# Recurrent attention layer on 8 cores: the sigmoid gate kept on chip, and the reciprocals moved to earlier places in ScalarE's order

## The chip, the cores and the metric

The kernel is one program on all eight cores of one Trainium2 chip (two dies of four cores). Each core takes one quarter of the tokens of one of the two batches: 1024 tokens of its own, and the 128 tokens before them as a run-up. The cores exchange nothing. The metric is the device time of the slowest core in microseconds (us), and less is better. Engines: PE is TensorE (matmuls), ACT is ScalarE, DVE is VectorE, POOL is GpSimd, SP is SyncE; "ACTq" and the like are the instructions that an engine's queue issues, such as DMAs.

## The reference

```
prev = concatenate([x[:, 1:2], x[:, :-1]], axis=1); xx = prev - x
xk, xv, xr, xg = x + xx*tm_k, x + xx*tm_v, x + xx*tm_r, x + xx*tm_g
r, k, v = xr @ Wr.T, xk @ Wk.T, xv @ Wv.T
g = sigmoid(xg @ Wg.T);  w = exp(-exp(time_decay))
# scan over time, per channel, a and b start at 0
out = (a + exp(u)*exp(k)*v) / (b + exp(u)*exp(k))
a, b = w*a + exp(k)*v, w*b + exp(k)
o = (sigmoid(r) * wkv * g) @ Wo.T
s = layernorm(o)*ln_g + ln_b;  y = x + s * silu(ffn(x))
```

All of this acts on x after a layer norm (the last `x +` takes the raw input). There are 2048 channels, 4096 tokens and two batches. The ffn has weights rounded to three values.

## The kernel before, in words

Everything is held with channels on the partitions, in 16 blocks of 128 channels. The program runs through blocks one after another, with a barrier of all engines between them: the layer norm of x and the four mixed inputs (written to device memory as `sxk`, `sxv`, `sxr`, `sxg`); the projections k, v and ffn (exp(k) is written to `sek`, v to `svd`); then the block that the change touches, here called the recurrent block; then the statistics of o and the final pass, which writes y.

The recurrent block has three phases on PE, 96 groups in all. A group is one output block of 128 channels by 512 tokens, and takes 16 matmuls (L1007) into one of eight PSUM banks. Groups 0 to 31 are r (phase R, `Wr`), 32 to 63 are g (phase G, `Wg`), 64 to 95 are o (phase O, `Wo`). Eight groups share one slab of weights: a slab is 16 tiles of 128x512 float32, which SP loads into two staging buffers `rgo_mw` (L839), and ACT casts to bf16 (L824) into one of two slab buffers `rgo_wbf`. There are 12 slabs, numbered 0 to 11. ACT casts slab s at group 8(s-1) of its order, once the slab two before it has been read; slabs 0 and 1 are cast at the start.

ACT also evicts every group from PSUM: sigmoid into `sr_sb` in R (L967), sigmoid into `rgo_sg` in G (L974), copy into `sr_sb` in O (L983). PE may be at most eight groups ahead of ACT's evictions, since there are eight banks. In G, each eviction is followed by a drain and a store of the tile to device memory, `ssg` (L978), and the tile's buffer (there are two) is taken again only after its store has landed.

Beside this runs the recurrence, in nine pieces of 128 tokens called lanes, 0 to 8 (lane 0 is the run-up). For each lane POOL loads exp(k) and v, 1 MB each, into the only buffers `r_ekb` and `r_vkb` (L853, L856), which it may do once the lane before has been finished. DVE multiplies them (L873), scans them (L879, L883), and adds the current token's part (L896, L900): this is the lane's core. ACT turns the denominator into its reciprocal, by Ln and Exp (L958, L960), called the reciprocal here. DVE multiplies numerator and reciprocal into `wkv_sb` (L921), which ends the lane. Then come the multiply with sigmoid(r), one lane at a time after phase R (L927), and the one with g (L933), one lane at a time after phase G: for it POOL loads the lane's slice of `ssg` back, channel-major, into `rgo_sgl` (L865). Phase O on PE waits for the last of these.

Where ACT does a lane's reciprocal is set by `SR[l]`, the group before whose eviction it stands, and where DVE does its parts by `PC`, `PQ`, `PSR` and `PGM`. An engine does its instructions in the order written. ACT's order at a group is: casts due there, reciprocal due there, eviction. `NG` is 96, `NR` 32, `NRG` 64 and `NL` 8, so that `alpha` is 7 and `SR` is 7, 14, ... 56 for lanes 1 to 8.

Of the kernel before, what the change touches and what calls it, by code (L numbers as in the profile page):

```python
# [23 lines left out]
def build_nc(C, T_OWN, LANE):  # L24
# [29 lines left out]
    ssg = nc.dram_tensor("ssg", [CH, 128, T_OWN], BF16).ap()  # L54
# [658 lines left out]
    with contextlib.ExitStack() as es:  # L713
# [51 lines left out]
        alpha = max(1, (NRG - 1) // (NL + 1))  # L765
        PC, SR, PQ = {0: 0}, {}, {}
        for l in range(1, NL + 1):
            PC[l] = 1 if l == 1 else PQ[l - 1]
            SR[l] = min(alpha * l, NRG - 1)
            PQ[l] = min(max(PC[l] + 1, SR[l] + 1), NG)  # L770
        prevpos = 0
        PSR, PGM = {}, {}
        for l in range(1, NL + 1):
            p1 = max(NR + 1, PQ[l] + 1, prevpos)
            PSR[l] = min(p1, NG)
            p2 = max(NRG + 1, PSR[l] + 1)
            PGM[l] = min(p2, NG)
            prevpos = p1
# [128 lines left out]
        def _(e):  # L907
# [3 lines left out]
            for g in range(NG + 1):  # L911
                for jj in v_casts_at.get(g, []):
                    emit_cast(e, jj)
                for kind, l in v_lane_at.get(g, []):
                    sl_ = slice((l - 1) * LANE, l * LANE)
# [14 lines left out]
                    else:  # L930
                        e.wait_ge(sem["st%d" % (l % 2)], st_sg[l])
                        e.drain()
                        inc(e.tensor_tensor(wkv_sb[:, :, sl_],  # L933
                                            wkv_sb[:, :, sl_],
                                            sgl[l % 2][:, :, :], OP.mult),
                            "sv")

        @blk.scalar
        def _(e):
# [3 lines left out]
            sgcnt = [b["sg0"], b["sg1"]]  # L943
            for g in range(NG):
# [299 lines left out]
```

## Time and profile before

| what | us |
|---|---|
| median of 2 runs | 1580.93 |
| the two runs | 1565.83 and 1596.03 |
| the profiled execution | 1562.74 |
| its span, slowest core (core 5) | 1561.2 |
| spans of all cores | 1534.2 to 1561.2 |
| recurrent block on core 5, from its first DMA to the last eviction | 774.0 to 1415.1 |

The profile shows one execution on the slowest core. The span runs from its first to its last instruction; the time of that execution is 1.5 us more. All moments below are us from the start of the span on core 5, unless another core is named.

### The profile page before, as it was taken

The numbers are of one execution on the slowest core, as the hardware profiler recorded it, in microseconds if no ns is written. First come the engines' busy times: TensorE is split into PE (matmuls) and PEld (weight loads), VectorE is DVE, ScalarE is ACT, GpSimd is POOL, SyncE is SP. The second block draws the span as 40 slices with busy tenths as digits, with TensorE's granted clock in tenths as the row PEclk, the third lists the DMA queues.
The fourth block names the chain that finished last, engine by engine and source line by source line (L and its number), as shares of the span: only waits on it lengthen the run. The fifth ranks groups of instructions, "written<-read, shape, count | busy, mean of one in ns | idle before, by whom it ended". The sixth has DMA issues, their size and how long they took to land. (4 is left out here: it accounts for less than half of the span.)

```text
span 1561.2 us, 12173 instructions; the slowest of 8 cores (1534.2 to 1561.2 us)
## 1 busy us (share of the span) xinstructions
PE 826.0 (53%) x3834; PEld 362.2 (23%) x3834; DVE 595.1 (38%) x969; ACT 473.5 (30%) x628; POOL 118.5 (8%) x190
## 2 busy tenths in 40 slices
PE   3532210068755699999506755519567009986200
PEld 0110000034322355544202322204223004332000
DVE  0159998010000106671035066635663420000497
ACT  4532222112121121222112444334334422337321
POOL 0012222000000000111100000000000020000010
PEclk9655555589977899999857877859788559999555
DMA  4458888753555635761184434564444381420287
GB/s 116 128 141 251 260 268 244 200 178 123 156 165 147 215 122 177 214 187 51 53 253 118 128 107 136 156 210 132 129 142 144 106 205 35 129 57 1 71 244 223
DMA packets 89216, 238.93 MB, mean 153 GB/s; under 512 B 11840, under 2 KB 15936, under 8 KB 89152
## 3 DMA queue, kind: packets, MB, share of 16 engines
q1 hardware_dynamic: 54432, 139.57, 33.1%
q0 software_dynamic: 20896, 76.56, 14.5%
q10 hardware_dynamic: 13824, 22.03, 4.5%
q8 instruction: 31, 0.51, 0.1%
q14 instruction: 33, 0.27, 0.1%
HBM read 180.44 MB, written 53.48 MB: 150 GB/s over the span
## 5 line engine op out<-in xcount | busy, mean ns | idle before, releaser
L1007 PE MATMUL rgo_ps<-mov_rg,rgo_wbf 128*128 128x512 bf16 x1024 | 237.3, 396 | 210.0 <-ACT rgo_wbf L824 68.4
L393 PE MATMUL g1ps<-mov_kv,g1wbf 128*128 128x512 bf16 (+1 forms) x1536 | 262.0, 336 | 118.3 <-DMA mov_kv<-sxk 46.2
L824 ACT ACTIVATE rgo_wbf<-rgo_mw 128x512 bf16<-128x512 f32 x192 | 119.6, 629 | 311.4 <-DMA rgo_mw<-wr 114.1
L393 PEld LDWEIGHTS g1ps<-mov_kv,g1wbf 128*128 128x128 bf16 x1536 | 133.2, 101 | 246.9 <-issue 132.0
L1007 PEld LDWEIGHTS rgo_ps<-mov_rg,rgo_wbf 128*128 128x128 bf16 x1024 | 103.0, 101 | 344.3 <-issue 234.0
L1007 PE MATMUL rgo_ps<-wkv_sb,rgo_wbf 128*128 128x512 bf16 x512 | 115.7, 390 | 86.5 <-DVE wkv_sb L933 78.7
L257 DVE CAST g1wbf<-g1mwstg 128x1024 bf16<-128x1024 f32 x24 | 16.7, 694 | 255.8 <-PE g1ps L393 95.6
L393 PE MATMUL g1ps<-xn_sb,g1wbf 128*128 128x512 bf16 x512 | 110.8, 379 | 1.5 <-DVE g1wbf L254 1.5
L321 ACT ACTIVATE g1row<-g1ps 128x512 f32<-128x512 f32 (+1 forms) x96 | 44.7, 492 | 147.0 <-PE g1ps L393 133.2
L1007 PEld LDWEIGHTS rgo_ps<-wkv_sb,rgo_wbf 128*128 128x128 bf16 x512 | 51.1, 100 | 151.1 <-issue 94.1
L561 PE MATMUL ps_sc<-fs_a,ones 128*1 128x512 f16 x64 | 32.3, 609 | 90.2 <-ACT fs_a L606 90.1
L873 DVE TENSOR_TENSOR r_vkb<-r_ekb,r_vkb 128x2048 f32<-128x2048 f32 x9 | 20.6, 2293 | 138.1 <-DMA r_vkb<-svd 138.1
L259 ACT ACTIVATE g1wbf<-g1mwstg 128x1024 bf16<-128x1024 f32 x24 | 25.4, 1056 | 132.6 <-DMA g1mwstg<-wv 78.2
L393 PEld LDWEIGHTS g1ps<-xn_sb,g1wbf 128*128 128x128 bf16 x512 | 50.0, 98 | 61.9 <-issue 2.0
L1072 DVE TENSOR_SCALAR stm<-qs 1x512 f32<-1x512 f32 x2 | 1.3, 674 | 158.1 <-PE qs L1063 158.1
L606 ACT ACTIVATE fs_a<-g1mwstg 128x1024 f16<-128x1024 f32 x32 | 33.7, 1057 | 87.3 <-DMA g1mwstg<-wf 83.2
L921 DVE TENSOR_TENSOR wkv_sb<-r_vkb,r_ekb 128x2048 bf16<-128x2048 f32 x8 | 18.3, 2292 | 99.1 <-ACT r_ekb L960 99.1
L879 DVE TENSOR_TENSOR_SCAN za<-w_rep,carry_a,r_vkb 128x128 f32<-128x128 f32 x144 | 55.0, 459 | 0.0
L883 DVE TENSOR_TENSOR_SCAN zb<-w_rep,carry_b,r_ekb 128x128 f32<-128x128 f32 x144 | 54.8, 458 | 0.0
L249 DVE TENSOR_SCALAR g1mwm<-g1mwstg,thr_sb 128x1024 f32<-128x1024 f32 x32 | 24.2, 756 | 79.0 <-PE g1ps L393 49.5
L328 ACT ACTIVATE g1g2s<-g1ps,v_bfv,scale_sb 128x512 bf16<-128x512 f32 x32 | 24.9, 777 | 83.3 <-PE g1ps L393 83.3
L503 PE MATMUL ps<-xh,ones 128*1 128x512 f16 (+1 forms) x48 | 23.9, 498 | 38.4 <-ACT xq L490 38.4
(120 smaller groups left out, 864.4 us busy)
## 6 DMA issues: line engine op xcount, KB each, us to landing
g1mwstg<-wf SPq DMA_DIRECT2D x64, 512.0 KB, 5.1
g1mwstg<-wk SPq DMA_DIRECT2D x32, 512.0 KB, 6.1
g1mwstg<-wv SPq DMA_DIRECT2D x32, 512.0 KB, 4.9
rgo_mw<-wr SPq DMA_DIRECT2D x64, 256.0 KB, 3.7
rgo_mw<-wg SPq DMA_DIRECT2D x64, 256.0 KB, 3.3
rgo_mw<-wo SPq DMA_DIRECT2D x64, 256.0 KB, 3.3
xstg<-x SPq DMA_DIRECT2D x16, 576.5 KB, 4.0
sek<-g1row POOLq DMA_DIRECT2D x16, 576.0 KB, 3.1
```

The lines of the kernel that those rows point to most:

```text
L249: e.tensor_single_scalar(mwm2[jj % 2][:, :], mwstg[jj % 2][:, :], thr_sb[:, :], OP.is_gt)
L259: e.activation(dstsl, mwstg[jj % 2][:, :], AF.Copy).then_inc(sem["scs"], 1)
L321: inc(e.activation(rowst[ro % 2][:, t0:t1], bank[:, :t1 - t0], fn), "sev")
L328: inc(e.activation(g2st[gk % 2][:, :t1 - t0], bank[:, :t1 - t0], AF.Silu, bias=s["bias_vec"][:, ocg:ocg + 1], scale=scale_sb[:, 0:1]), "sev")
L393: mm = e.matmul(bank[:, :t1 - t0], wbf[hh % 2][:, ic, oc * 128:(oc + 1) * 128], s["mov"][:, ic, t0:t1], start=(ic == 0), stop=(ic == CH - 1))
L503: e.matmul(ps1[j][:, :t1 - t0], ones16[:, :], xh16[:, ci, t0:t1], start=(ci == 0), stop=(ci == CH - 1))
L561: mm = e.matmul(ps_sc[:, :q1 - q0], ones16[:, :], habs[sl_ % 2][:, q0:q1], start=(sl_ == 0 and j == 0), stop=(sl_ == NSL - 1 and j == len( ...
L606: inc(e.activation(habs[sl_ % 2][:, :], g1mwstg[sl_ % 2][:, :], AF.Abs), "scv")
L824: e.activation(wbf[ss % 2][:, ic, :], mwstg[jj % 2][:, :], AF.Copy).then_inc(sem["scs"], 1)
L879: e.tensor_tensor_scan(za[:, ci, 1:1 + LANE], w_rep[:, ci, :], vkb[:, ci, :], carry_a[:, ci:ci + 1], OP.mult, OP.add)
L883: e.tensor_tensor_scan(zb[:, ci, 1:1 + LANE], w_rep[:, ci, :], ekb[:, ci, :], carry_b[:, ci:ci + 1], OP.mult, OP.add)
L1007: mm = e.matmul(bank[:, :t1 - t0], wbf[ss % 2][:, ic, oc * 128:(oc + 1) * 128], phs[p]["mov"][:, ic, t0:t1], start=(ic == 0), stop=(ic == ...
```

## The change

The tile of sigmoid(g) no longer goes to device memory and back. There are six buffers `rgo_sg` instead of two, and DVE multiplies each tile (128x512) straight into `wkv_sb` after ACT has written it; ACT waits for the multiply six tiles back before it takes a buffer again. The store, its drain, the eight loads and `rgo_sgl` go. Besides, `SR[l]` becomes 2l, so the reciprocals stand at groups 2, 4, ... 16, and DVE's positions follow: all cores come before phase G, the multiplies with sigmoid(r) stand at 33 to 40.

```diff
+        NSG = 6
         sgst = [ec(nc.sbuf_tensor("rgo_sg%d" % i, [128, 512], BF16))
-                for i in range(2)]
-        sgl = [ec(nc.sbuf_tensor("rgo_sgl%d" % i, [128, CH, LANE], BF16))
-               for i in range(2)]
+                for i in range(NSG)]
...
-        alpha = max(1, (NRG - 1) // (NL + 1))
...
-            SR[l] = min(alpha * l, NRG - 1)
+            SR[l] = min(2 * l, NG - 1)
             PQ[l] = min(max(PC[l] + 1, SR[l] + 1), NG)
...
-            p1 = max(NR + 1, PQ[l] + 1, prevpos)
-            PSR[l] = min(p1, NG)
-            p2 = max(NRG + 1, PSR[l] + 1)
-            PGM[l] = min(p2, NG)
-            prevpos = p1
+            PSR[l] = min(max(NR + l, PQ[l] + 1, prevpos + 1), NG)
+            prevpos = PSR[l]
...
+        gpos = 0
+        for k in range(NGp):
+            _p, sl_g, oc_g, tj_g = g_info(NR + k)
+            t1k = TC_OWN[tj_g][1]
+            Lk = (t1k + LANE - 1) // LANE
+            gpos = min(max(gpos, NR + k + 1, PSR[Lk]), NG)
+            v_lane_at.setdefault(gpos, []).append(("gmul", k))
...
-            e.wait_ge(sem["sg0"], b["sg0"] + 16 * ((NGp + 1) // 2))
-            e.wait_ge(sem["sg1"], b["sg1"] + 16 * (NGp // 2))
-            for l in range(1, NL + 1):
-                if l >= 3:
-                    e.wait_ge(sem["sv"], b["sv"] + svord[("gm", l - 2)])
-                sl_ = slice((l - 1) * LANE, l * LANE)
-                e.dma_start(sgl[l % 2][:, :, :],
-                            ssg[:, :, sl_].transpose([1, 0, 2])
-                            ).then_inc(sem["st%d" % (l % 2)], 16)
...
+                    if kind == "gmul":
...
+                        e.wait_ge(sem["sev"], b["sev"] + NR + l + 1)
+                        e.drain()
+                        inc(e.tensor_tensor(wkv_sb[:, ocg_k, t0k:t1k],
+                                            wkv_sb[:, ocg_k, t0k:t1k],
+                                            sgst[l % NSG][:, :t1k - t0k],
+                                            OP.mult), "sv")
+                        continue
...
                 elif p == 1:
                     k = g - NR
-                    if k >= 2:
-                        sgp = "sg%d" % (k % 2)
-                        e.wait_ge(sem[sgp], sgcnt[k % 2])
-                    inc(e.activation(sgst[k % 2][:, :t1 - t0],
+                    if k >= NSG:
+                        e.wait_ge(sem["sv"],
+                                  b["sv"] + svord[("gmul", k - NSG)])
+                    inc(e.activation(sgst[k % NSG][:, :t1 - t0],
                                      bank[:, :t1 - t0], AF.Sigmoid), "sev")
-                    e.drain()
-                    sgp = "sg%d" % (k % 2)
-                    e.dma_start(ssg[ocg, :, t0:t1], sgst[k % 2][:, :t1 - t0]
-                                ).then_inc(sem[sgp], 16)
```

On ACT, at the first slab of phase R, before: the last cast of slab 1 (L824), evictions (L967), the reciprocal of lane 1 (L958, L960), and the first casts of slab 2.

```order
L824 ACTIVATE rgo_wbf<-rgo_mw 128x512 [waits sw1]
L967 ACTIVATE sr_sb<-rgo_ps 128x512 [waits smm] x7
L958 ACTIVATE r_ekb<-r_ekb 128x2048 [waits sden]
L960 ACTIVATE r_ekb<-r_ekb 128x2048
L967 ACTIVATE sr_sb<-rgo_ps 128x512 [waits smm]
L824 ACTIVATE rgo_wbf<-rgo_mw 128x512 [waits smm,sw0]
L824 ACTIVATE rgo_wbf<-rgo_mw 128x512 [waits smm,sw1]
```

And the same place in the changed program, where the casts are L820, the evictions L957 and the reciprocals L948 and L950.

```order
L820 ACTIVATE rgo_wbf<-rgo_mw 128x512 [waits sw1]
L957 ACTIVATE sr_sb<-rgo_ps 128x512 [waits smm] x2
L948 ACTIVATE r_ekb<-r_ekb 128x2048 [waits sden]
L950 ACTIVATE r_ekb<-r_ekb 128x2048
L957 ACTIVATE sr_sb<-rgo_ps 128x512 [waits smm] x2
L948 ACTIVATE r_ekb<-r_ekb 128x2048 [waits sden]
L950 ACTIVATE r_ekb<-r_ekb 128x2048
L957 ACTIVATE sr_sb<-rgo_ps 128x512 [waits smm] x2
L948 ACTIVATE r_ekb<-r_ekb 128x2048 [waits sden]
L950 ACTIVATE r_ekb<-r_ekb 128x2048
L957 ACTIVATE sr_sb<-rgo_ps 128x512 [waits smm] x2
L820 ACTIVATE rgo_wbf<-rgo_mw 128x512 [waits smm,sw0]
```

Three reciprocals, those of lanes 1 to 3, now stand between the two sets of casts, two evictions apart, where one stood before. Lanes 4 to 7 follow in the same way after the casts of slab 2, and lane 8 stands right behind the casts of slab 3.

On DVE, from the end of the last lane's core to phase O, before: L900 ends the core, L921 ends a lane, L927 multiplies with sigmoid(r), L933 with g.

```order
L900 SCALAR_TENSOR_TENSOR r_ekb<-r_ekb,eu_sb,zb 128x128 x16
L927 TENSOR_TENSOR wkv_sb<-wkv_sb,sr_sb 128x16x128 [waits sev]
L921 TENSOR_TENSOR wkv_sb<-r_vkb,r_ekb 128x16x128 [waits srd]
L927 TENSOR_TENSOR wkv_sb<-wkv_sb,sr_sb 128x16x128 [waits sev]
L933 TENSOR_TENSOR wkv_sb<-wkv_sb,rgo_sgl 128x16x128 [waits st1]
L933 TENSOR_TENSOR wkv_sb<-wkv_sb,rgo_sgl 128x16x128 [waits st0]
```

And in the changed program, with L887, L919, L925 and the new L908.

```order
L887 SCALAR_TENSOR_TENSOR r_ekb<-r_ekb,eu_sb,zb 128x128 x16
L919 TENSOR_TENSOR wkv_sb<-r_vkb,r_ekb 128x16x128 [waits srd]
L925 TENSOR_TENSOR wkv_sb<-wkv_sb,sr_sb 128x16x128 [waits sev] x4
L908 TENSOR_TENSOR wkv_sb<-wkv_sb,rgo_sg 128x512 [waits sev]
L925 TENSOR_TENSOR wkv_sb<-wkv_sb,sr_sb 128x16x128 [waits sev] x4
L908 TENSOR_TENSOR wkv_sb<-wkv_sb,rgo_sg 128x512 [waits sev] x31
```

All eight multiplies with sigmoid(r) now stand behind the last lane, and 32 multiplies of 128x512 take the place of the eight that waited for a load (st0, st1); they wait for ACT's evictions (sev) alone.

## Rows read from the trace of the kernel before

**Rows 1.** The page: its first line, and part 5, the costliest groups

```profile
span 1561.2 us, 12173 instructions; the slowest of 8 cores (1534.2 to 1561.2 us)
...
L1007 PE MATMUL rgo_ps<-mov_rg,rgo_wbf 128*128 128x512 bf16 x1024 | 237.3, 396 | 210.0 <-ACT rgo_wbf L824 68.4
...
L824 ACT ACTIVATE rgo_wbf<-rgo_mw 128x512 bf16<-128x512 f32 x192 | 119.6, 629 | 311.4 <-DMA rgo_mw<-wr 114.1
```

**Rows 2.** Waits, 770 to 1300 us: who waited for whom, total, times, longest

```profile
DVE r_vkb L873 <- DMA r_vkb<-svd: 138.1, 9, 19.9
...
DVE wkv_sb L921 <- ACT r_ekb L960: 99.1, 8, 33.2
...
PE rgo_ps L1007 <- DVE wkv_sb L933: 78.7, 1, 78.7
...
ACT rgo_sg L974 <- DMA ssg<-rgo_sg: 27.9, 16, 6.5
```

**Rows 3.** Timeline of ACT, end of slab 0: start, duration, instruction

```profile
872.04 3.51 ACT L967 ACTIVATE sr_sb<-rgo_ps 128x512 bf16<-128x512 f32 x7
875.57 1.28 ACT L958 ACT_TABLE_LOAD   x1
876.86 1.91 ACT L958 ACTIVATE r_ekb<-r_ekb 128x2048 f32<-128x2048 f32 x1
878.84 1.91 ACT L960 ACTIVATE r_ekb<-r_ekb 128x2048 f32<-128x2048 f32 x1
880.77 1.28 ACT L967 ACT_TABLE_LOAD   x1
```

**Rows 4.** Timeline of DVE: end of lane 2, lane 3, start of lane 7

```profile
928.48 2.29 DVE L921 TENSOR_TENSOR wkv_sb<-r_vkb,r_ekb 128x2048 bf16<-128x2048 f32 x1 [6.20 <-ACT r_ekb L960]
945.05 2.29 DVE L873 TENSOR_TENSOR r_vkb<-r_ekb,r_vkb 128x2048 f32<-128x2048 f32 x1 [14.27 <-DMA r_vkb<-svd]
...
964.15 4.28 DVE L900 SCALAR_TENSOR_TENSOR r_ekb<-r_ekb,eu_sb,zb 128x128 f32<-128x128 f32 x16
974.38 2.29 DVE L921 TENSOR_TENSOR wkv_sb<-r_vkb,r_ekb 128x2048 bf16<-128x2048 f32 x1 [5.96 <-ACT r_ekb L960]
...
1147.67 2.29 DVE L873 TENSOR_TENSOR r_vkb<-r_ekb,r_vkb 128x2048 f32<-128x2048 f32 x1 [12.02 <-DMA r_vkb<-svd]
```

**Rows 5.** The tile r_vkb: its loads, from issue to landing

```profile
DMA to landing us min/median/max: 10.2/13.0/18.2
```

**Rows 6.** Timeline of ACT, from phase R to phase G

```profile
976.99 1.16 ACT L824 ACTIVATE rgo_wbf<-rgo_mw 128x512 bf16<-128x512 f32 x2
...
1013.37 2.04 ACT L967 ACTIVATE sr_sb<-rgo_ps 128x512 bf16<-128x512 f32 x4
...
1023.37 0.62 ACT L967 ACTIVATE sr_sb<-rgo_ps 128x512 bf16<-128x512 f32 x1
...
1070.20 0.58 ACT L974 ACTIVATE rgo_sg<-rgo_ps 128x512 bf16<-128x512 f32 x1
```

**Rows 7.** Timeline of PE: starts of phases G and O, last slab

```profile
1049.20 58.13 PE L1007 MATMUL rgo_ps<-mov_rg,rgo_wbf 128*128 128x512 bf16 x256 [51.45 <-DMA mov_rg<-sxg]
...
1290.93 56.75 PE L1007 MATMUL rgo_ps<-wkv_sb,rgo_wbf 128*128 128x512 bf16 x256 [78.70 <-DVE wkv_sb L933]
...
1384.96 29.47 PE L1007 MATMUL rgo_ps<-wkv_sb,rgo_wbf 128*128 128x512 bf16 x128 [4.20 <-ACT sr_sb L983]
```

**Rows 8.** Timeline of ACT, phase O

```profile
1350.57 4.00 ACT L983 ACTIVATE sr_sb<-rgo_ps 128x512 bf16<-128x512 f32 x8
1354.39 1.21 ACT L824 ACTIVATE rgo_wbf<-rgo_mw 128x512 bf16<-128x512 f32 x2
...
1384.24 4.00 ACT L983 ACTIVATE sr_sb<-rgo_ps 128x512 bf16<-128x512 f32 x8
...
1414.53 0.60 ACT L983 ACTIVATE sr_sb<-rgo_ps 128x512 bf16<-128x512 f32 x1 [2.86 <-PE rgo_ps L1007]
```

**Rows 9.** Line L933, the multiply with g: ns min, median, max; first and last start

```profile
L933 DVE TENSOR_TENSOR wkv_sb<-wkv_sb,rgo_sgl x8: 1224/1226/1226, 1259.1 to 1289.3; 128x2048 bf16<-128x2048 bf16 x8
```

More of the change, by code:

```diff
@@ L53, in build_nc @@
     sg2 = nc.dram_tensor("sg2", [CH, 128, T_OWN], BF16).ap()
-    ssg = nc.dram_tensor("ssg", [CH, 128, T_OWN], BF16).ap()
     es0 = contextlib.ExitStack()
@@ L768, in build_nc @@
             PC[l] = 1 if l == 1 else PQ[l - 1]
-            SR[l] = min(alpha * l, NRG - 1)
+            SR[l] = min(2 * l, NG - 1)
             PQ[l] = min(max(PC[l] + 1, SR[l] + 1), NG)
+        PSR = {}
         prevpos = 0
-        PSR, PGM = {}, {}
         for l in range(1, NL + 1):
-            p1 = max(NR + 1, PQ[l] + 1, prevpos)
-            PSR[l] = min(p1, NG)
-            p2 = max(NRG + 1, PSR[l] + 1)
-            PGM[l] = min(p2, NG)
-            prevpos = p1
+            PSR[l] = min(max(NR + l, PQ[l] + 1, prevpos + 1), NG)
+            prevpos = PSR[l]
         v_lane_at = {}
@@ L808, in build_nc @@
             st_lane[l] = sttot[l % 2]
-        st_sg = {}
-        for l in range(1, NL + 1):
-            sttot[l % 2] += 16
-            st_sg[l] = sttot[l % 2]
         cnt["st0"], cnt["st1"] = sttot[0], sttot[1]
@@ L858, in _ @@
                             ).then_inc(sem[stp], 16)
-            e.wait_ge(sem["sg0"], b["sg0"] + 16 * ((NGp + 1) // 2))
-            e.wait_ge(sem["sg1"], b["sg1"] + 16 * (NGp // 2))
-            for l in range(1, NL + 1):
-                if l >= 3:
-                    e.wait_ge(sem["sv"], b["sv"] + svord[("gm", l - 2)])
-                sl_ = slice((l - 1) * LANE, l * LANE)
-                e.dma_start(sgl[l % 2][:, :, :],
-                            ssg[:, :, sl_].transpose([1, 0, 2])
-                            ).then_inc(sem["st%d" % (l % 2)], 16)
         def lane_core(e, l):
@@ L914, in _ @@
                 for kind, l in v_lane_at.get(g, []):
+                    if kind == "gmul":
+                        _p, sl_g, oc_g, tj_g = g_info(NR + l)
+                        t0k, t1k = TC_OWN[tj_g]
+                        ocg_k = sl_g * OSL + oc_g
+                        e.wait_ge(sem["sev"], b["sev"] + NR + l + 1)
[5 more added lines that the diff above has]
+                        continue
                     sl_ = slice((l - 1) * LANE, l * LANE)
@@ L929, in _ @@
                                             sr_sb[:, :, sl_], OP.mult), "sv")
-                    else:
-                        e.wait_ge(sem["st%d" % (l % 2)], st_sg[l])
-                        e.drain()
[L933 to L936, printed above, removed]
         @blk.scalar
@@ L942, in _ @@
                 recip_at.setdefault(SR[l], []).append(l)
-            sgcnt = [b["sg0"], b["sg1"]]
             for g in range(NG):
@@ L970, in _ @@
                     k = g - NR
-                    if k >= 2:
-                        sgp = "sg%d" % (k % 2)
-                        e.wait_ge(sem[sgp], sgcnt[k % 2])
-                    inc(e.activation(sgst[k % 2][:, :t1 - t0],
+                    if k >= NSG:
+                        e.wait_ge(sem["sv"],
+                                  b["sv"] + svord[("gmul", k - NSG)])
+                    inc(e.activation(sgst[k % NSG][:, :t1 - t0],
                                      bank[:, :t1 - t0], AF.Sigmoid), "sev")
-                    e.drain()
-                    sgp = "sg%d" % (k % 2)
-                    e.dma_start(ssg[ocg, :, t0:t1], sgst[k % 2][:, :t1 - t0]
-                                ).then_inc(sem[sgp], 16)
-                    sgcnt[k % 2] += 16
-                    cnt[sgp] += 16
                 else:
```

1 line of the change is left out of this document (removed).

## The prediction

> **What bounds the kernel now.** I read the page first, then who waited for whom in the recurrent block, then the timelines of ACT, DVE and PE there. The changed code runs only between 774 and 1415 us, so only that stretch can gain or lose. The page [rows 1] shows PE's r and g matmuls busy for 237.3 us with 210.0 us of idle time between them, and ACT's 192 weight casts at 629 ns with 311.4 us of idle time in front. Neither engine is full; they hand work to each other.
>
> The loop that sets the pace is ACT's. Per slab it casts 16 tiles, each when its load has landed (from 976.99 to 1013.37 us, 36.4 us) [rows 6], does one lane's reciprocal, and evicts eight groups, 3.51 us for seven, 0.5 each [rows 3]. PE needs 29.47 us for a slab [rows 7] and waits for those evictions. Where no lane's load runs beside the casts, they take 1354.39 to 1384.24, 29.85 us, and a slab's period is 1350.57 to 1384.24, 33.7 us [rows 8].
>
> Beside this runs the chain of lanes, which has its own floor, since `r_ekb` and `r_vkb` are single buffers. Lane 3 shows it [rows 4]: lane 2 ends at 928.48 + 2.29 = 930.77; the loads make DVE wait 14.27 us to 945.05; the core ends at 964.15 + 4.28 = 968.43, which is 23.4 us; the reciprocal follows; L921 starts at 974.38 and ends at 976.67. That is 45.9 us from lane to lane, nearly the 46 to 47 us of ACT's loop. Before, one reciprocal per seven groups arrives about when its lane is ready: DVE waits for ACT 99.1 us in all (8 times, 33.2 of it once) and 138.1 us for loads [rows 2].
>
> At the end of phase G, PE waits 78.7 us for the last multiply with g [rows 2], and ACT loses 27.9 us in that phase waiting for the stores of its tiles.
>
> **The change part by part.** The order of ACT puts the reciprocals of lanes 2 to 8 two groups apart. Two evictions are 1 us of work; the lane needs more than 40. ACT is in order, so at each reciprocal it stands still until DVE has finished that lane's core. Queued behind it are the evictions, for which PE waits as soon as its eight banks are full, and the casts of slabs 2 and 3, for which SP's loads wait. So until lane 8's reciprocal the block goes at the pace of the lanes, and only 16 groups are evicted in that time.
>
> Length of that stretch. Lane 1 loses five evictions ahead of its reciprocal (5 x 0.5 = 2.5 us), which then ends at 878.84 + 1.91 - 2.5 = 878.25, and lane 1 ends at 880.7. One lane then costs load wait + 23.4 core + reciprocal + 2.3 for L921. The reciprocal, when ACT stands waiting for it, is a table load, Ln and Exp: from 875.57 to 880.75, 5.2 us [rows 3], and with 0.3 us of hand-over 5.5. For the load wait I take 12.5 us where the weights stand still (ACT casts nothing): lane 7 before loaded while ACT was evicting, and waited 12.02 [rows 4]. The bounds are 10.2, the shortest landing of such a load [rows 5], and 15, a little over the 14.27 that a load beside casts took. Unloaded lanes then cost 12.5 + 23.4 + 5.5 + 2.3 = 43.7 us, and there are five of them (2, 3, 5, 6, 7). Lanes 4 and 8 load beside the casts of slabs 2 and 3: 15 + 31.2 = 46.2 us. Their casts (two evictions with a table load, 2.4, and 36.4) end 38.8 us after the reciprocal before, the core 2.3 + 15 + 23.4 = 40.7 us after it, so the core is last. The sum is 5 x 43.7 + 2 x 46.2 = 310.9 us, lane 8 ends at 1191.6, and its reciprocal at 1189.2. With both bounds on five lanes the sum moves by -12 to +13 us.
>
> The Trainium skill, ScalarE: Activation LUTs, section "What ACT_TABLE_LOAD costs", puts a switch of tables at about 2.66 us, load and drain, where the row shows 1.28 us and Ln 0.01 us behind it [rows 3]. By the Trainium skill each of seven lanes would cost 1.4 us more, and the sum be 9.7 us longer; the sum goes by the row.
>
> The rest of phase R. ACT loads its table and evicts groups 16 to 23 (1.3 + 4.0, to 1194.5), casts slab 4 with no lane beside it (29.85, to 1224.4), and evicts groups 24 to 31 (4.0, to 1228.4); PE had slab 3 done by 1221. Before, that eviction ended at 1023.37 + 0.62 = 1024.0 [rows 6]. So phase R ends 204.4 us later.
>
> The Trainium skill, DMA: Bandwidth & Descriptors, section "Issuing engines are not separate DMA queues", says that loads issued by different engines share the same 16 DMA engines. The rows agree: casts take 36.4 us beside a lane's load and 29.85 without, a lane's load 14.27 beside casts and 12.02 without [rows 4, 6, 8]. If they were separate, all of these would be equal and phases G and O would gain 6.5 us less per slab.
>
> Phases G and O. The g inputs replace the r inputs, as before: PE started 1049.20 - 1024.0 = 25.2 us after the last eviction [rows 6, 7], with a lane's 2 MB beside it. That load is gone; I take 22 us, bounds 18 and 25.2. PE then needs 29.6 for slab 4, so ACT has evicted it at 1280.6 (its casts are done at 1228.4 + 46.2 = 1274.6 at the latest, by 1070.20 - 1024.0). Then every slab costs 29.85 + 4.0: slabs 5, 6 and 7 are evicted, with the casts of 6, 7 and 8 before them, at 1314.5, 1348.4 and 1382.3. No reciprocal, store or store's wait is left there. The multiplies with sigmoid(r) (eight of 1.2 us) run while PE waits for inputs. Those with g are a quarter of L933's 1.226 us [rows 9], 0.31 to at most 1.23 us each, beside ACT with six buffers; I cost them at 0.6 us once, for the last. At 1.23 ACT would wait for two per slab, some 2 us, 8 in all.
>
> So PE starts phase O at 1383 without the 78.7 us wait. But that wait had hidden the casts of slab 9, which now stand open: casts to 1412.2, and PE's slab 8 ends at 1412.5. Evictions 4.1, casts of slab 10 29.85, evictions 4.0, casts of slab 11 29.85: 1480.4. From there 1414.53 + 0.60 - 1384.24 = 30.9 us [rows 8]: the last eviction ends at 1511.3. Before, it ended at 1415.1. From the end of R this is 282.9 us against 391.1, so G and O gain 108.2 us of the 204.4 that R loses.
>
> Sum: +96.2 us. The profiled execution has a span of 1561.2 and 1.5 us around it, so 1562.7 + 96.2 = 1658.9. The median of the runs shown is 1.2% above that execution, by which it would be 1677; the lower of the two runs is at 1565.8. I take 1665.
>
> **The rivals.** A, the lanes do not hold ACT up. If each reciprocal found its core finished, R would be ACT's own work: from 872.0, eight evictions and three reciprocals with two table loads each (4.0 + 3 x 6.5), casts 36.4, 4.0 + 4 x 6.5, casts 36.4, 4.0 + 6.5, casts 29.85, 4.0: 1043, and the block ends at 1326. The run would take 1473, faster. It wins from the point where the seven lane steps sum to under 310.9 - 96.2 = 214.7, 30.7 us each. Core, reciprocal and L921 alone are 31.2. For it speaks that DVE waited for ACT in every lane before; against it, that in lanes 2 and 3 this was about 6 us, which is the reciprocal itself [rows 4].
>
> B, the casts keep the 36.4 us even with the lanes gone, since other cores load too: seven slabs x 6.5 = 45 us more, 1704 by the execution. Against it stands the period of 33.7 in phase O, where all cores did the same [rows 8].
>
> C, PE's slow start counts. PE is left with two groups per lane, and its idle stretches before cost it something: the first 256 matmuls of phase O took 56.75 us, against 29.47 for 128 after a gap of 4.2 [rows 7]. That is no more than 1.5 us per start, and 9 slabs would make 14: 1673. In the lanes' stretch two groups fit in 43.7 us at any rate seen.
>
> D, the gain in G and O is larger and R's loss smaller (a lane step near 36 us, from loads of 5 us), which ends near 1600, within 2%. No load here landed in under 10.2 us [rows 5].
>
> **How the numbers follow.** Forecast 0.72, with C inside it; its own range is 1635 to 1700, from the bounds above (-12 and +13 for loads, -4 and +3 for the g inputs, +8 for multiplies, +14 for C) and the 1.2% between execution and median. B 0.12, something longer still 0.04, between forecast and D 0.06, D 0.04, A 0.02. The range takes in B in part: 1630 to 1710. A measurement of this kernel tells about 2% from no change. Faster 0.02, within 2% 0.04, slower 0.94.
>
> **What would show it.** Right: POOL's loads of lanes 2 to 8 come 43 to 47 us apart; ACT sits idle some 30 us before each Ln of lanes 2, 3, 5, 6 and 7; PE runs two groups per lane until about 1190; phase G starts near 1250; slab periods of 33 to 35 us after it; no wait of PE at the start of phase O; the last eviction near 1511. Wrong: lane steps under 40 us, or evictions in G that wait for L908, or casts that still take 36 us behind lane 8. The forecast fails as a whole if ACT's Ln of lane 2 starts within a few us of lane 1's.

## The result, and the profile after

| | before | after |
|---|---|---|
| median, us | 1563.0 (10 runs) | 1651.15 (11 runs) |
| all runs, us | 1547.53 to 1604.38 | 1641.99 to 1663.23 |
| ratio | | 1.0599, 95% interval 1.0553 to 1.0645 |
| span of the slowest core, profiled | 1561.2 (core 5) | 1644.2 (core 2) |
| recurrent block on that core | 641.1 | 738.0 |

The changed kernel is 6.0% slower. The ratio is taken over the executions in which no die ran slow, the medians over all that are listed, so the two do not divide exactly. The forecast was 1665 us; its sum was 96.2 us on 1562.7, which is 6.2%. The recurrent block starts at 759.94 us on the core of the profile after, against 774.03 before. The blocks ahead of it vary between cores (746.3 to 774.0 us over the eight cores before), so the stages are compared by their lengths. The table gives them from the starts and ends of ACT's evictions in the two traces. These are the slowest core of each; as the mean of all eight cores the block takes 642.3 us before and 733.0 after, 90.7 more.

| stage of the block, us | before | forecast | after |
|---|---|---|---|
| start to last eviction of R | 250.0 | 454.4 | 451.6 |
| within it, lane 1's reciprocal to lane 8's | | 310.9 | 304.9 |
| phase G, to its last eviction | 225.6 | 153.9 | 153.9 |
| phase O, to its last eviction | 165.6 | 129.0 | 132.6 |
| sum, before rounding | 641.1 | 737.3 | 738.0 |

The page after, its first line and its costliest groups in the block (line numbers of the changed kernel: L991 matmuls, L820 casts, L948 the Ln of a reciprocal, L908 the new multiplies):

```profile
span 1644.2 us, 12161 instructions; the slowest of 8 cores (1619.4 to 1644.2 us)
...
L991 PE MATMUL rgo_ps<-mov_rg,rgo_wbf 128*128 128x512 bf16 x1024 | 245.9, 406 | 358.6 <-ACT sr_sb L957 252.2
...
L820 ACT ACTIVATE rgo_wbf<-rgo_mw 128x512 bf16<-128x512 f32 x192 | 120.0, 633 | 297.2 <-DMA rgo_mw<-wr 115.6
...
L908 DVE TENSOR_TENSOR wkv_sb<-wkv_sb,rgo_sg 128x512 bf16<-128x512 bf16 x32 | 13.6, 425 | 130.5 <-ACT rgo_sg L964 128.0
...
L948 ACT ACT_TABLE_LOAD x8 | 10.3, 1283 | 177.5 <-DVE r_ekb L887 177.5
```

Against [rows 1], PE's r and g matmuls are as busy as before (245.9 us against 237.3), but the idle time between them has grown from 210.0 to 358.6 us, and what ended most of it is an eviction (L957). The table load in front of Ln, which waited for nothing worth a line before, now has 177.5 us of idle time before it, ended by DVE's L887, the last step of a lane's core. ACT stands still there. The new multiplies take 425 ns each, where the forecast had bounds of 0.31 and 1.23 us.

Who waited for whom after, from 770 to 1480 us (total, times, longest):

```profile
PE rgo_ps L991 <- ACT sr_sb L957: 252.2, 8, 36.8
ACT L948 <- DVE r_ekb L887: 177.5, 6, 35.6
...
DVE r_vkb L860 <- DMA r_vkb<-svd: 121.0, 9, 19.7
...
PE rgo_ps L991 <- DMA mov_rg<-sxg: 24.3, 1, 24.3
PE rgo_ps L991 <- ACT rgo_sg L964: 14.4, 2, 10.8
...
ACT rgo_sg L964 <- DVE wkv_sb L908: 3.5, 1, 3.5
```

The 78.7 us of PE before phase O and the 27.9 us of ACT for its stores [rows 2] are gone. In their place PE waits 252.2 us for evictions of phase R in eight pieces, and ACT 177.5 us for DVE in six: 34.8 to 35.6 us at each of lanes 2, 3, 5, 6 and 7, and 1.4 at lane 8. Lane 4 is not among them, since ACT's casts of slab 2 ended after its core. That is the chain PE, ACT, DVE, load: the engine that one row waits for is the one that waits in the next.

ACT's timeline, at lane 2's reciprocal, at lane 8's, and at the first slab of phase G:

```profile
860.96 1.91 ACT L948 ACTIVATE r_ekb<-r_ekb 128x2048 f32<-128x2048 f32 x1
...
902.60 1.28 ACT L948 ACT_TABLE_LOAD   x1 [35.35 <-DVE r_ekb L887]
903.89 1.91 ACT L948 ACTIVATE r_ekb<-r_ekb 128x2048 f32<-128x2048 f32 x1
905.87 1.91 ACT L950 ACTIVATE r_ekb<-r_ekb 128x2048 f32<-128x2048 f32 x1
...
1164.60 1.28 ACT L948 ACT_TABLE_LOAD   x1 [1.42 <-DVE r_ekb L887]
...
1171.10 4.03 ACT L957 ACTIVATE sr_sb<-rgo_ps 128x512 bf16<-128x512 f32 x8
...
1253.77 3.51 ACT L964 ACTIVATE rgo_sg<-rgo_ps 128x512 bf16<-128x512 f32 x7
1260.80 0.60 ACT L964 ACTIVATE rgo_sg<-rgo_ps 128x512 bf16<-128x512 f32 x1 [3.53 <-DVE wkv_sb L908]
```

And DVE's, lanes 1 and 2, then the start of lane 4:

```profile
865.01 2.29 DVE L919 TENSOR_TENSOR wkv_sb<-r_vkb,r_ekb 128x2048 bf16<-128x2048 f32 x1 [31.62 <-ACT r_ekb L950]
879.14 2.29 DVE L860 TENSOR_TENSOR r_vkb<-r_ekb,r_vkb 128x2048 f32<-128x2048 f32 x1 [11.84 <-DMA r_vkb<-svd]
...
898.23 4.29 DVE L887 SCALAR_TENSOR_TENSOR r_ekb<-r_ekb,eu_sb,zb 128x128 f32<-128x128 f32 x16
907.94 2.29 DVE L919 TENSOR_TENSOR wkv_sb<-r_vkb,r_ekb 128x2048 bf16<-128x2048 f32 x1 [5.42 <-ACT r_ekb L950]
...
967.07 2.29 DVE L860 TENSOR_TENSOR r_vkb<-r_ekb,r_vkb 128x2048 f32<-128x2048 f32 x1 [14.16 <-DMA r_vkb<-svd]
```

One lane step, from 865.01 to 907.94, is 42.9 us, in the parts that the forecast used: 2.29 for L919, 11.84 of waiting for the load, 23.38 of core (879.14 to 898.23 + 4.29), and 5.42 until L919 may start. ACT's table load starts 0.08 us after the core ends. Lane 4's load ran beside the casts of slab 2, and its wait is 14.16. On all eight cores the stretch from lane 1's reciprocal to lane 8's takes 304.9 to 307.5 us.

PE's timeline, start of the lanes' stretch, one of its steps, slab 3, phase G, phase O:

```profile
859.30 16.69 PE L991 MATMUL rgo_ps<-mov_rg,rgo_wbf 128*128 128x512 bf16 x64 [10.35 <-ACT sr_sb L957]
909.84 8.43 PE L991 MATMUL rgo_ps<-mov_rg,rgo_wbf 128*128 128x512 bf16 x32 [33.84 <-ACT sr_sb L957]
...
1171.84 29.56 PE L991 MATMUL rgo_ps<-mov_rg,rgo_wbf 128*128 128x512 bf16 x128 [35.79 <-ACT sr_sb L957]
1225.68 57.56 PE L991 MATMUL rgo_ps<-mov_rg,rgo_wbf 128*128 128x512 bf16 x256 [24.29 <-DMA mov_rg<-sxg]
...
1366.57 29.47 PE L991 MATMUL rgo_ps<-wkv_sb,rgo_wbf 128*128 128x512 bf16 x128 [11.23 <-ACT rgo_wbf L820]
1396.70 27.79 PE L991 MATMUL rgo_ps<-wkv_sb,rgo_wbf 128*128 128x512 bf16 x128 [0.66 <-ACT sr_sb L967]
```

PE does 32 matmuls, two groups, per lane step, after 33 to 37 us of waiting. Its granted clock over 900 to 1160 us, in which it is busy for 54 of 260 us, is 0.61 of full speed on average, so it is at the 1.2 GHz level for most of that stretch. Over 880 to 1024 before (busy for 83 of 144 us) it was 0.80, and over 1300 to 1500 after (170 of 200 us), where slabs follow each other, it is 0.93. In slab 3, after 35.79 us of idle time, 128 matmuls took 29.56 us, as the last slab before did [rows 7]. The 32 matmuls of a step took 8.4 to 9.8 us of its 42 to 46, and PE waited 32 us or more behind each of them. So the lower clock is an effect of the waiting here, not its cause.

### The profile page after: what moved, and what is told of

Read it like the earlier page. It is cut to its first block and busy times, and to the rows that moved or that the text cites. A ratio compares the mean times of both kernels' runs of the same rounds, so it can differ in the third digit from the quotient of the medians.

```text
span 1644.2 us, 12161 instructions; the slowest of 8 cores (1619.4 to 1644.2 us)
## 1 busy us (share of the span) xinstructions
PE 836.0 (51%) x3834; PEld 364.1 (22%) x3834; DVE 598.7 (36%) x993; ACT 469.5 (29%) x628; POOL 110.8 (7%) x182
## 3 DMA queue, kind: packets, MB, share of 16 engines
q0 software_dynamic: 19744, 72.36, 12.5%
## 5 line engine op out<-in xcount | busy, mean ns | idle before, releaser
L991 PE MATMUL rgo_ps<-mov_rg,rgo_wbf 128*128 128x512 bf16 x1024 | 245.9, 406 | 358.6 <-ACT sr_sb L957 252.2
L991 PEld LDWEIGHTS rgo_ps<-mov_rg,rgo_wbf 128*128 128x128 bf16 x1024 | 104.8, 103 | 499.7 <-issue 395.0
L820 ACT ACTIVATE rgo_wbf<-rgo_mw 128x512 bf16<-128x512 f32 x192 | 120.0, 633 | 297.2 <-DMA rgo_mw<-wr 115.6
L991 PE MATMUL rgo_ps<-wkv_sb,rgo_wbf 128*128 128x512 bf16 x512 | 118.6, 397 | 23.4 <-ACT sr_sb L967 12.1
L991 PEld LDWEIGHTS rgo_ps<-wkv_sb,rgo_wbf 128*128 128x128 bf16 x512 | 51.7, 101 | 90.3 <-issue 35.0
L908 DVE TENSOR_TENSOR wkv_sb<-wkv_sb,rgo_sg 128x512 bf16<-128x512 bf16 x32 | 13.6, 425 | 130.5 <-ACT rgo_sg L964 128.0
L948 ACT ACT_TABLE_LOAD x8 | 10.3, 1283 | 177.5 <-DVE r_ekb L887 177.5
```

What stands on the lines that cost most here:

```text
L820: e.activation(wbf[ss % 2][:, ic, :], mwstg[jj % 2][:, :], AF.Copy).then_inc(sem["scs"], 1)
L991: mm = e.matmul(bank[:, :t1 - t0], wbf[ss % 2][:, ic, oc * 128:(oc + 1) * 128], phs[p]["mov"][:, ic, t0:t1], start=(ic == 0), stop=(ic == ...
```

## The experiments

Each kernel below ran beside the kernel before on the same chip; ratios are to that, with 95% intervals. The experiments ran in three sets, on three chips, so between sets the ratios are to be compared and not the medians. The lengths of stages are read as in the table above, each on the slowest core of its profile; line numbers are those of each kernel's own program.

**One part of the change alone: the move without the new gate.** The kernel before, with the reciprocals at 2l; sigmoid(g) still goes through device memory.

```diff
-            SR[l] = min(alpha * l, NRG - 1)
+            SR[l] = min(2 * l, NRG - 1)
```

> The kernel before with only SR[l] = min(2l, NRG - 1); the store of sigmoid(g), its loads and the lane-wise multiply stay. Theory: phase R gets about 200 us longer as in the changed kernel, phase G loses its reciprocals, but each eviction with its store takes 1.2 us instead of 0.5 and the wait before phase O stays: about 56 us over the changed kernel, 1705 us (1690 to 1725). Rival 2 (the tile-wise multiply costs, the move does not): near the kernel before, 1550 to 1600. Rival 3 (the store path costs nothing once the reciprocals are gone): as the changed kernel, 1640 to 1665.

Measured: 1725.9 us, ratio 1.108 (1.0986 to 1.1174). The block takes 804.5 us, 163.4 more than before; up to the last eviction of R it takes 450.7, as in the changed kernel (451.6). The changed kernel is 66.4 us faster than this in the block. So the two edits pull against each other: the move costs about 163 us and the gate on chip wins about 66 behind it, and 97 remain. Phase G and the start of phase O in this kernel (waits and PE's timeline):

```profile
ACT rgo_sg L974 <- DMA ssg<-rgo_sg: 23.6, 19, 2.8
...
1343.20 30.68 PE L1007 MATMUL rgo_ps<-mov_rg,rgo_wbf 128*128 128x512 bf16 x128 [13.32 <-ACT rgo_sg L974]
1439.84 57.78 PE L1007 MATMUL rgo_ps<-wkv_sb,rgo_wbf 128*128 128x512 bf16 x256 [65.95 <-ACT rgo_wbf L824]
```

The wait before O is still there (65.95 us, put down to the last cast here), and ACT still waits 23.6 us for stores in phase G, although no lane's load runs there any more. Rivals 2 and 3 of the expectation fall: the move is the part that costs, and the gate on chip, with its tile-wise multiply, the part that gains. The measured value is 1 us outside the expected range; I had taken 9.6 us for eight evictions with stores, and in this kernel those of the second slab of G go from 1298.84 to 1311.41, 12.6 us.

**The same change with the reciprocals spread over phase R.**

```diff
-            SR[l] = min(2 * l, NG - 1)
+            SR[l] = min(4 * l, NG - 1)
```

> The changed kernel with SR[l] = 4l in place of 2l: reciprocals at groups 4, 8, ... 32, all still before phase G's multiplies. Theory (ACT stands at each reciprocal for a lane, and what is queued behind it, evictions and casts, is what is lost): the lanes take as long as before, but 32 groups instead of 16 are evicted beside them, so the stretch with slabs 3 and 4 behind lane 8 goes: about 66 us less than the changed kernel, 1585 us (1570 to 1605). Rival 1 (the lanes' total length is the cost, wherever their reciprocals stand): no difference, 1640 to 1660. Rival 2 (the reciprocals' move costs little, the tile-wise multiply in phase G is what costs): also 1640 to 1660.

Measured: 1594.3 us, ratio 1.0212 (1.0148 to 1.0276), 58.2 us less than the changed kernel in the block (679.8 against 738.0). PE in a step of this kernel, and at the start of phase G; then ACT's last eviction of the first slab of G:

```profile
911.91 15.71 PE L991 MATMUL rgo_ps<-mov_rg,rgo_wbf 128*128 128x512 bf16 x64 [26.02 <-ACT sr_sb L957]
...
1159.83 30.14 PE L991 MATMUL rgo_ps<-mov_rg,rgo_wbf 128*128 128x512 bf16 x128 [99.63 <-DMA mov_rg<-sxg]
...
1201.20 0.60 ACT L964 ACTIVATE rgo_sg<-rgo_ps 128x512 bf16<-128x512 f32 x1 [5.19 <-DVE wkv_sb L908]
```

PE does four groups a step instead of two. The first lane's reciprocal to the eighth's takes 326.4 us, more than the 304.9 of the changed kernel, and yet the kernel is faster: what counts is how much work of PE lies beside the lanes, not only how long they take. Rivals 1 and 2 fall. Phase R is 72.0 us shorter than in the changed kernel, but phase G 15.1 us longer (169.0 against 153.9), and that is where the 8 us missing from the expected 66 lie. PE starts G 22.8 us after the last eviction of R instead of 14.2, with lane 8's load beside the g inputs, and ACT waits 2.65 and 5.19 us for multiplies with g, which stand behind lane 8 in DVE's order, instead of 3.53.

**Two lane buffers, in the changed kernel.**

```diff
-        ekb = ec(nc.sbuf_tensor("r_ekb", [128, CH, LANE], F32))
-        vkb = ec(nc.sbuf_tensor("r_vkb", [128, CH, LANE], F32))
+        ekbs = [ec(nc.sbuf_tensor("r_ekb%d" % i, [128, CH, LANE], F32))
+                for i in range(2)]
+        vkbs = [ec(nc.sbuf_tensor("r_vkb%d" % i, [128, CH, LANE], F32))
+                for i in range(2)]
...
-                if l >= 1:
-                    key = ("q", l - 1) if l - 1 >= 1 else ("core", 0)
+                ekb, vkb = ekbs[l % 2], vkbs[l % 2]
+                if l >= 2:
+                    key = ("q", l - 2) if l - 2 >= 1 else ("core", 0)
```

> The changed kernel with two buffers each for exp(k) and v, so that a lane's loads run beside the lane before. Theory (serial chain load, core, reciprocal, multiply): five lane steps fall from 43 to 31.4 us, those of lanes 4 and 8 become ACT's casts and stay near 44: about 60 us less than the changed kernel, 1590 us (1575 to 1605). Rival 1 (ACT's waits are due to something else than the chain, as its evictions or weight loads): no difference, 1640 to 1660. Rival 4 (loads beside cores slow each other or the casts, and half is given back): 1615 to 1630.

Measured: 1594.7 us, ratio 1.022 (1.016 to 1.028). Lane 1's reciprocal to lane 8's takes 237.9 us instead of 304.9. DVE's timeline, lanes 1 and 2:

```profile
873.78 2.29 DVE L924 TENSOR_TENSOR wkv_sb<-r_vkb,r_ekb 128x2048 bf16<-128x2048 f32 x1 [42.67 <-ACT r_ekb L956]
876.16 2.29 DVE L864 TENSOR_TENSOR r_vkb<-r_ekb,r_vkb 128x2048 f32<-128x2048 f32 x1
...
904.95 2.29 DVE L924 TENSOR_TENSOR wkv_sb<-r_vkb,r_ekb 128x2048 bf16<-128x2048 f32 x1 [5.42 <-ACT r_ekb L956]
```

The load's wait is gone and the step is 31.2 us (873.78 to 904.95), the sum of core, reciprocal and L924. The block takes 671.4 us, 66.7 less than in the changed kernel, and the stretch gives 67.0 of them. So the serial chain is what ACT waited for. It also bears on the breakeven of rival A, seven steps of 30.7 us: here five steps are 31.2 to 31.4 us and those of lanes 4 and 8 are set by ACT's casts (43.7 and 38.0), and with no lane but the first waiting for a load the kernel is still 2.2% slower than before.

**Four weight staging buffers, in the changed kernel.**

```diff
+        NMW = 4
         mwstg = [ec(nc.sbuf_tensor("rgo_mw%d" % i, [128, SW], F32))
-                 for i in range(2)]
+                 for i in range(NMW)]
...
-                if jj >= 2:
-                    eng, sname, tgt = castrec[jj - 2]
+                if jj >= NMW:
+                    eng, sname, tgt = castrec[jj - NMW]
```

> The changed kernel with four weight staging buffers instead of two. Theory: the stretch from lane 1's reciprocal to lane 8's keeps its seven steps (some 308 us), since the lanes hold it and not the weights; lane 1's reciprocal comes some 30 us earlier, as slabs 0 and 1 are cast sooner, and the slabs behind lane 8 go from 33.7 to PE's 29.5 us: about 58 us less, 1593 us (1575 to 1610). Rival (the weight loads held the stretch too): under 1560.

Measured: 1583.3 us, ratio 1.0114 (1.0041 to 1.0187). The idle time of ACT in front of its casts, for weight loads, falls from 290.1 us (three rows, wr, wg, wo) to 121.3:

```profile
  DMA rgo_mw<-wr: 56.7, 37
  DMA rgo_mw<-wg: 34.4, 31
  DMA rgo_mw<-wo: 30.2, 30
...
887.70 1.28 ACT L950 ACT_TABLE_LOAD   x1 [35.33 <-DVE r_ekb L889]
930.41 1.28 ACT L950 ACT_TABLE_LOAD   x1 [35.13 <-DVE r_ekb L889]
```

But the stretch from lane 1 to lane 8 takes 306.0 us, where it took 304.9: ACT still stands 35 us at five of the seven steps, and 15 to 16 at lanes 4 and 8, where its casts are done sooner. The weights do not hold that stretch. The gain is before and behind it, as expected: lane 1's reciprocal comes 77.0 us after the block's start instead of 101.0, and from lane 8's reciprocal to the end it takes 278.2 us instead of 332.1. The block is 76.8 us shorter where 58 was expected; the value is within the expected range.

**The gate on chip without moving the reciprocals.** The tile-wise multiply needs all lanes' `wkv_sb` done, and that ties it to the early reciprocals: by the order of the program it could not run with 7l, as ACT would wait for a multiply that stands behind a lane whose reciprocal ACT has yet to do. Multiplying sigmoid(g) into `sr_sb`, which holds sigmoid(r), needs no lane. Each lane's `wkv_sb` is then multiplied with the product once, after phase G. These eight multiplies stand behind the others in DVE's order; the lines that place them are among those not shown.

```diff
-        NSG = 6
+        NSG = 10
...
-            SR[l] = min(2 * l, NG - 1)
+            SR[l] = min(7 * l, NG - 1)
...
-            PSR[l] = min(max(NR + l, PQ[l] + 1, prevpos + 1), NG)
+            PSR[l] = min(max(2 * NR + 1, PQ[l] + 1, prevpos), NG)
...
-            t1k = TC_OWN[tj_g][1]
-            Lk = (t1k + LANE - 1) // LANE
-            gpos = min(max(gpos, NR + k + 1, PSR[Lk]), NG)
+            gpos = min(max(gpos, NR + k + 1), NG)
...
-                        inc(e.tensor_tensor(wkv_sb[:, ocg_k, t0k:t1k],
-                                            wkv_sb[:, ocg_k, t0k:t1k],
+                        inc(e.tensor_tensor(sr_sb[:, ocg_k, t0k:t1k],
+                                            sr_sb[:, ocg_k, t0k:t1k],
```

> The gate kept on chip, but multiplied into sr_sb (sigmoid(r)) instead of wkv_sb, so that it needs no lane; ten buffers; the reciprocals back at 7l; one multiply per lane with the product after phase G (10 us before phase O). Theory: phase R as in the kernel before, phase G about 28 us shorter (no stores, no waits for them), the start of phase O some 29 us earlier against the end of G: 1506 us (1490 to 1525), faster than both. Rival 1 (the lanes in phase G hold ACT up by the ring of buffers, since DVE is in a core when a multiply is due): gain under 20 us, 1545 to 1560. Rival 2 (the wait before phase O was hidden by the casts of slab 9 altogether): 1530 to 1540.

Measured: 1507.2 us, ratio 0.9676 (0.9619 to 0.9734): faster than both kernels. DVE's timeline at the end of phase G, and PE's at the start of phase O:

```profile
1204.99 3.52 DVE L907 TENSOR_TENSOR sr_sb<-sr_sb,rgo_sg 128x512 bf16<-128x512 bf16 x7
1213.24 2.29 DVE L918 TENSOR_TENSOR wkv_sb<-r_vkb,r_ekb 128x2048 bf16<-128x2048 f32 x1 [4.73 <-ACT r_ekb L949]
...
1219.77 10.44 DVE L924 TENSOR_TENSOR wkv_sb<-wkv_sb,sr_sb 128x2048 bf16<-128x2048 bf16 x8
...
1230.57 57.19 PE L990 MATMUL rgo_ps<-wkv_sb,rgo_wbf 128*128 128x512 bf16 x251 [39.70 <-DVE wkv_sb L924]
```

Seven multiplies with g are done while DVE waits for lane 8's reciprocal, eight more behind it, and then the eight lane multiplies take 10.44 us. The idle time of PE in front of phase O is 39.70 us instead of 78.70 [rows 2]. The block takes 586.0 us, 55 less than before: 27 in phase G and 28 in phase O.

**The price of the multiplies with g**, in that version. It leaves out 31 of the 32 multiplies and ACT's wait for them, so it does not compute what the reference does.

```diff
-            v_lane_at.setdefault(gpos, []).append(("gmul", k))
+            if k == NGp - 1:
+                v_lane_at.setdefault(gpos, []).append(("gmul", k))
...
-                    if k >= NSG:
-                        e.wait_ge(sem["sv"],
-                                  b["sv"] + svord[("gmul", k - NSG)])
```

> Leaves out 31 of the 32 multiplies with sigmoid(g) and ACT's wait for them, from the version with the gate fused into sr_sb; everything else stays. Theory (they run in DVE's idle time): the same as that version, 1507 us, at most 5 less. Rival (they hold ACT's evictions or the start of phase O): 15 us less or more, under 1495.

Measured: 1501.7 us, ratio 0.9638 (0.9601 to 0.9674), which overlaps that of the whole version (0.9619 to 0.9734). The multiplies cost nothing that these runs can tell; 32 of them at 0.425 us are 13.6 us of DVE's time.

**Which loop holds the pace.** From the fused version, with two lane buffers alone, with four weight buffers alone, and with both. The edits are those shown above.

> The fused version with two buffers each for exp(k) and v alone. Theory: the lanes no longer bind, but ACT's loop (36 casts, 4 evictions, 6.5 reciprocal) does, at the same 47 us: 1500 us (1490 to 1512). Rival (only the lanes set the pace before): some 80 us less, 1420 to 1440.

> The fused version with four weight staging buffers alone. Theory: the casts get faster, but in phases R and G the lanes' chain of 46 us holds the pace; gains only at the start of the block (casts of slabs 0 and 1) and in phase O: 1477 us (1460 to 1500). Rival 1 (only the casts set the pace before): some 80 us less, 1420 to 1440. Rival 2 (casts are bound by DMA bandwidth): 1500 to 1510.

> The fused version with two buffers each for exp(k) and v AND four weight staging buffers instead of two. Theory (two loops of about 46 us, the lanes' chain and ACT's casts, lie side by side, and each is bound by the latency of its loads): only both together free the pace; a slab goes to PE's 29.5 us and something: some 100 us less than the fused version, 1400 us (1370 to 1440). Rival (the DMA engines or the memory are full and set both): under 30 us, 1475 to 1510.

| fused version with | ratio to before | median, us |
|---|---|---|
| nothing more | 0.9676 (0.9619 to 0.9734) | 1507.2 |
| two lane buffers | 0.9634 (0.9589 to 0.9678) | 1499.2 |
| four weight buffers | 0.9307 (0.9266 to 0.9348) | 1447.8 |
| both | 0.8896 (0.8847 to 0.8945) | 1386.5 |

Two lane buffers alone change nothing that the ratios tell: ACT's casts hold the same pace. Both together give 11.0% against the kernel before, and PE then runs whole stretches without waiting for evictions. Its timeline in that version, slabs 0 and 1, and phase O, all four slabs in one piece:

```profile
810.09 57.23 PE L998 MATMUL rgo_ps<-mov_rg,rgo_wbf 128*128 128x512 bf16 x256 [61.51 <-ACT rgo_wbf L823]
...
1118.92 113.37 PE L998 MATMUL rgo_ps<-wkv_sb,rgo_wbf 128*128 128x512 bf16 x512 [22.27 <-DVE wkv_sb L931]
```

Four weight buffers alone gained 3.7 points of ratio, about 58 us, where 30 was expected; 1447.8 is outside the expected range of 1460 to 1500 and not as low as rival 1's. With them ACT waits for the lanes; its timeline at lane 2's reciprocal, and DVE's at the load in front of it:

```profile
891.29 1.28 ACT L949 ACT_TABLE_LOAD   x1 [13.89 <-DVE r_ekb L888]
...
867.82 2.29 DVE L861 TENSOR_TENSOR r_vkb<-r_ekb,r_vkb 128x2048 f32<-128x2048 f32 x1 [16.85 <-DMA r_vkb<-svd]
```

That step is 48 us. The block is 50.5 us shorter on the slowest cores (58.7 as the mean of all eight), in three parts. Lane 1's reciprocal comes 76.4 us after the block's start instead of 99.6. Behind lane 8's, PE does its four slabs of phase O in 112.4 us with one start instead of three, and 12.5 us go. Both parts had been named in the expectation. The third had not: the stretch from lane 1 to lane 8 is 324.7 us against 339.6, a step of 46.4 us on average instead of 48.5. So the lanes' chain does hold that stretch with four weight buffers, at its 46 us, but the two loops were not quite of the same length: some 2 us of each step had been ACT's casts.

**The move by itself, where nothing else waits.** The version with both, and the reciprocals at 2l instead of 7l. No multiply needs a lane there, so the place of the reciprocals is the only difference.

```diff
-            SR[l] = min(7 * l, NG - 1)
+            SR[l] = min(2 * l, NG - 1)
```

> The fused version with two lane buffers and four weight staging buffers, and SR[l] = 2l instead of 7l: the one thing moved is where ACT does the reciprocals; no lane is needed by phase G in this version. Theory (seven lane steps of some 31 us stand in a row before group 16 is evicted, and nothing after makes up for it, since that version runs at PE's pace): about 130 us more than with 7l, 1515 us (1490 to 1540). Rival (the place costs only where the lanes are slow, as in the changed kernel): within 30 us of 1386.

Measured: 1504.2 us, ratio 0.9601 (0.9525 to 0.9677), against 0.8896 with 7l. ACT's timeline at the reciprocals of lanes 2 and 3:

```profile
871.55 1.28 ACT L955 ACT_TABLE_LOAD   x1 [23.61 <-DVE r_ekb L892]
902.73 1.28 ACT L955 ACT_TABLE_LOAD   x1 [23.60 <-DVE r_ekb L892]
```

A step is 31.2 us, and ACT stands still for 23.6 of it. The seven steps take 219.6 us, with two groups evicted in each. From the block's start to the eviction of group 16 it takes 299.9 us, against 145.8 with 7l: 154.1 more. Behind it 43.3 us come back, which the expectation had put at nothing: no lane is left there, so PE starts phase G 17.3 us after the last eviction instead of 27.3, and does its four slabs in 112.3 us without waiting for one. The block takes 586.1 us against 475.4. So with lanes as short as they can be made here, the place of the reciprocals alone costs 111 us of the block, or 7 points of ratio.

## Why the prediction was right

- *ACT stands still at each reciprocal until the core is done, and the lanes set the pace to lane 8.* Shown by 177.5 us of ACT's waiting, 176.0 of it in five pieces of about 35 us, by two groups per step on PE, and by the kernels with 4l, with two lane buffers and with four weight buffers, which moved the time as this theory says and not as the others. The signs given for it came: POOL's loads of lanes 2 to 8 are 42.4 to 46.1 us apart, and ACT's idle time before Ln is 35 us, where I wrote some 30 (the terms of the sum give 36).
- *310.9 us from lane 1's reciprocal to lane 8's.* It measured 304.9. An unloaded step was 42.4 to 43.2 us against 43.7 forecast. The load's wait was 11.3 to 12.1 us, below the 12.5 taken; the reciprocal with its hand-over 5.42 against 5.5. Lane 8's load waited 13.80 us against 15. Of one step the order was the other way round: in lane 4's the casts of slab 2 ended last, 0.9 us after the core, where I had the core last. Against the 6.0 us that the stretch was shorter, the rest of phase R took 2.5 more, as the casts of slab 4 took 32.6 us and not 29.85. The rule of the Trainium skill on a table switch (ScalarE: Activation LUTs, "What ACT_TABLE_LOAD costs", 2.66 us with its drain) would have made every step 1.4 us longer; the traces show 1.28 for the load and Ln 0.01 behind it, so on this chain the row decides.
- *Loads and casts slow each other.* Lane 4's load beside casts waited 14.16 us, lane 2's without them 11.84, which agrees with the forecast and with the Trainium skill (DMA: Bandwidth & Descriptors, "Issuing engines are not separate DMA queues").
- *Phase G in 153.9 us.* It measured 153.9, but that exact hit is luck: terms were off and cancelled. The wait for the g inputs was 14.2 us (1211.5 to 1225.68), where I took 22 with bounds of 18 and 25.2: the term was mis-sized, and the lane's load beside it before had cost some 11 us and not 3. That gained little, since ACT's casts of slab 5 now set the evictions of slab 4, at 1253.77. Then ACT waited 3.53 us for a multiply, at 1260.80, which I had costed at nothing and had named as a sign of being wrong: four multiplies with sigmoid(r) stand between the first and the second with g in DVE's order, and six buffers do not cover them. Slab 4 was evicted 49.9 us after the end of R against 52.2 forecast, and the three periods behind it were 35.9, 33.6 and 34.6 us against 33.85 each, 2.4 more together.
- *Phase O in 129.0 us* measured 132.6. The 11.23 us that PE stands idle in front of it are not the old wait: PE starts 1.1 us behind ACT's last eviction of G, where the sum had 0.7. The periods of its slabs were 34.4 to 35.6 us against 33.85, since PE's matmuls took up to 30.7 us a slab and the casts up to 31.8. That the wait of 78.7 us had hidden the casts of slab 9, so that only part of it comes back, held: phase O is 33.0 us shorter, not 78.7.
- *The sum.* +96.2 us was forecast for the block, and +97.0 measured between the slowest cores of the two profiles; as a ratio 6.2% against 6.0%. That the block agrees to 1 us is in part luck: as the mean of all eight cores it is +90.7, since after the change the cores of one die take 722.8 to 733.7 us and those of the other 738.0 to 738.8. Of the 14 us between 1665 and the median of 1651, 6 are the choice of a base: the sum gave 1658.9, and 1665 leaned towards the two runs' median of 1581, where ten runs gave 1563.0. The other 8 are the difference between +96.2 and the +88 of the medians, and what makes it is not shown.
- *Rival A* (lanes do not hold ACT) fell by the profile. *B* (casts stay at 36.4 us) fell: behind lane 8 slabs had periods of 33.6 to 35.9, and only the casts beside the g inputs took 36.2. *C* (slow starts of PE) had no support in the row that it was read from, since 56.75 us for 256 matmuls is less than twice 29.47, and it cost nothing in the lanes' stretch: 32 matmuls took 8.4 to 9.8 us there against 7.4, a quarter of [rows 7], and PE waited 32 us or more behind them. In phase O it could not be told apart from the rest, and is a few us at most. *D* (short loads) fell: the shortest wait was 11.3.

What stays open: why eight evictions with stores took up to 12.7 us in phase G when no lane's load ran beside them (the first experiment), and how the 4 us of phase O divide between PE and the weight loads.

## What to carry to other kernels

An in-order engine that also feeds the matmul engine must not be given a step of a slow serial chain before that chain can be ready: count the work that stands between two such steps, and compare it with the chain's own step. Here 1 us of evictions stood between steps of 43 us, and moving the step alone cost 111 us with short lanes and 163 with long ones, more than the device-memory round trip that it made room for. Before moving a chain forward so that another part can be fused, look for an operand to fuse into that does not depend on the chain; here sigmoid(r) was there, and that turned 6% slower into 3% faster.

## What the runs showed that I had not expected

- Two loops of nearly the same length lay side by side, and the profile before shows DVE busy for 55% and ACT for 44% of phase R (880 to 1024 us). Freeing the lanes alone changed the time by less than the measurement tells, freeing the weights alone gave 3.7 points of ratio, and both 7.8.
- The load of one lane (2 MB in two issues) held up 4 MB of inputs, which were issued on another engine's queue, by some 10 us. In the six kernels with such a load at that place (before, 4l, and fused with neither, either or both kinds of buffers more) PE started phase G 22.8 to 27.3 us after the last eviction of R; in the five without one (changed, move only, changed with two lane buffers, changed with four weight buffers, fused with both and 2l) 13.5 to 17.3.
- Four staging buffers of 256 KB instead of two cut ACT's waits for weights from 290.1 to 121.3 us, while the landing time of one load rose only from 3.4 to 4.1 us (medians): the weights had been bound by how many loads were under way, more than by the DMA engines.
